# Another order of the work on three engines in the loop over pairs

### What is the reference?

```python
x = x + conv11x11_depthwise(group_norm(x, 32))        # kernels built from 4 points
t = to_tokens(x)                                      # 16 x 256 tokens x 96 channels
qkv = layer_norm(t) @ w_attn                          # 6 heads of 16
q, k = rope(q), rope(k)                               # x*cos + partner*sin
t = t + softmax(causal(q @ k.T) / 4) @ v @ w_proj
h = gelu(quantise(layer_norm(t) @ sign(W1).T + b1))   # sign of W minus its group's mean
t = t + quantise(h @ sign(W2).T + b2)
```

### What does the change do?

In the step over pairs, GpSimd does both sines ahead of the two third parts. ScalarE applies layer norm ahead of the copy-out of the second image, and does group norm of a later pair ahead of the cast of the first parts. VectorE weighs the next pair after the cosine and the second parts of the older image, and does both rotations ahead of the second parts of the first image. The instructions are the same, and so are the waits in front of each. The code ahead of and behind the loops is not changed.

```diff
@@ gpsimd, step_a @@
                 if n0 >= 2:
                     sines(i, n0 - 2, 0)
+                    sines(i, n0 - 2, 1)
                 if n0 >= 3:
                     third(i, n0 - 3, 1)
                 if n0 >= 2:
-                    sines(i, n0 - 2, 1)
                     third(i, n0 - 2, 0)
@@ scalar, step_a @@
+                if n0 >= 1:
+                    ln_apply(i, n0 - 1)
                 if n0 >= 2:
                     qkv_out(i, n0 - 2, 1)
-                if n0 >= 1:
-                    ln_apply(i, n0 - 1)
                 if n0 >= 3:
                     second_cast(i, n0 - 3, 1)
-                if n0 >= 2:
-                    first_parts(i, n0 - 2, 0)
                 if n0 == 2:
                     act.wait_ge(s_gshift, 3)
                 if n0 + 2 < PAIRS and n0 >= 1:
                     normalise(i, n0 + 2)
+                if n0 >= 2:
+                    first_parts(i, n0 - 2, 0)
                 if n0 >= 1:
                     ln_out(i, n0 - 1)
@@ vector, step_a @@
                 if n0 >= 1:
                     add_conv(i, n0 - 1)
                     ln_stats(i, n0 - 1)
-                if n0 + 1 < PAIRS:
-                    weigh(i, n0 + 1)
                 if n0 >= 2:
                     cosines(i, n0 - 2, 0)
                 if n0 >= 3:
                     second_parts(i, n0 - 3, 1)
+                if n0 + 1 < PAIRS:
+                    weigh(i, n0 + 1)
                 if n0 >= 2:
                     rotate(i, n0 - 2, 0)
-                if n0 >= 2:
                     cosines(i, n0 - 2, 1)
+                    rotate(i, n0 - 2, 1)
                     second_parts(i, n0 - 2, 0)
-                    rotate(i, n0 - 2, 1)
```

### What did one profiled run look like?

One profiled execution on the slowest core, in us unless ns is written; L12 is line 12 of the kernel. 1 busy time (PEld: TensorE's weight loads), 2 busy tenths in 40 slices (PEclk: granted clock), 3 DMA queues, 4 the chain that ended last, 5 costly groups with the idle time before them and its releaser, 6 DMA issues.

```text
span 274.1 us, 5405 instructions
## 1 busy us (share of the span) xinstructions
PE 229.6 (84%) x1814; PEld 171.9 (63%) x1814; DVE 196.1 (72%) x516; ACT 140.4 (51%) x324; POOL 103.5 (38%) x123
## 2 busy tenths in 40 slices
PE   6487496987977986788999999799899779999990
PEld 5367485876876874556887777578765425555450
DVE  3858648758758878667887776756385768988966
ACT  1331326557555546276686567656767406145260
POOL 2201124474474555454345323474446253110102
PEclk9759979999999999999999999999999799999996
DMA  4951501101149699313455654430000000101103
GB/s 119 257 164 51 170 10 54 41 17 54 37 87 117 118 120 123 30 31 93 98 93 112 105 90 90 99 78 1 4 0 4 0 2 0 43 0 44 45 0 100
DMA packets 28797, 18.52 MB, mean 68 GB/s; under 512 B 3837, under 2 KB 28130, under 8 KB 28770
## 3 DMA queue, kind: packets, MB, share of 16 engines
q1 hardware_dynamic: 27168, 16.89, 32.4%
q10 hardware_dynamic: 1602, 1.29, 2.0%
HBM read 4.26 MB, written 1.57 MB: 21 GB/s over the span
## 4 chain that ended last, share of the span: by engine, by line
PE 47%; DVE 11%; issue 6%; POOL 4%; ACT 3%; DVEq 0%; POOLq 0%; ACTq 0%
PE bank L1621 7%; PE bank L1741 7%; PE bank L1564 6%; PE bank L1499 5%; DVE nmax L1065 4%; PE bank L1502 3%; PE bank L1532 3%; PE bank L1567 3%; PE bank L1589 2%; PE bank L1513 1%; PE bank L1605 1%; POOL parts L490 1%; PE bank L1534 1%; DVE qr_ring L997 1%; PE bank L1762 1%
## 5 line engine op out<-in xcount | busy, mean ns | idle before, releaser
L1065 DVE TENSOR_REDUCE nmax<-bank 128x3 f32<-128x384 f32 x64 | 45.4, 751 | 21.4 <-PE bank L1502 21.3
L712 ACT ACTIVATE pt_ring<-bank 128x384 f32<-128x384 f32 x96 | 41.9, 490 | 16.4 <-PE bank L1534 15.7
L520 POOL TENSOR_SCALAR_AFFINE_SELECT pt_ring<-pt_ring 128x512 f32<-128x512 f32 x48 | 31.2, 652 | 48.9 <-ACT pt_ring L712 48.6
L1499 PE MATMUL bank<-stack 96*128 96x128 bf16 x192 | 31.0, 247 | 3.9 <-DVE nmax L1065 2.4
L490 POOL TENSOR_TENSOR parts<-rest_ring,parts 96x512 bf16<-96x512 f32 x16 | 20.5, 1282 | 29.1 <-ACT parts L644 29.1
L1502 PE MATMUL bank<-mask,ident 128*128 128x128 bf16 x192 | 30.9, 219 | 0.0
L1399 PE MATMUL bank<-xs_ring,toep 128*128 128x192 f32 x144 | 28.1, 342 | 1.2 <-DVE xs_ring L930 1.2
L1399 PEld LDWEIGHTS bank<-xs_ring,toep 128*128 128x128 f32 x144 | 25.3, 200 | 2.8 <-issue 2.1
L1499 PEld LDWEIGHTS bank<-stack 96*128 96x128 bf16 x192 | 18.4, 98 | 10.1 <-issue 6.4
L1741 PE MATMUL bank<-parts,w_b 128*96 128x512 f32 (+1 forms) x60 | 23.1, 492 | 1.5 <-issue 1.3
L1532 PE MATMUL bank<-stack 97*128 97x256 bf16 x96 | 23.0, 274 | 1.5 <-ACT pt_ring L712 1.2
(11 more groups left out here) (157 smaller groups left out, 499.2 us busy)
## 6 DMA issues: line engine op xcount, KB each, us to landing
stack<-parts SPq DMA_DIRECT2D x96, 96.0 KB, 3.6
pt_ring<-xs_ring SPq DMA_DIRECT2D x14, 120.0 KB, 2.3
tok<-in_x_tok SPq DMA_DIRECT2D x4, 384.0 KB, 7.7
out<-xs_ring SPq DMA_DIRECT2D x4, 288.0 KB, 2.6
stack<-in_x ACTq DMA_DIRECT2D x2, 384.0 KB, 8.5
stack<-nmax_t SPq DMA_DIRECT2D x32, 1.5 KB
pt_ring<-xs_ring SPq DMA_DIRECT2D x14, 36.0 KB, 1.9
stack<-in_x SPq DMA_DIRECT2D x2, 192.0 KB, 4.4
```

The lines of the kernel that those rows point to most:

```text
L520: nc.gpsimd.affine_select(out=v, in_=v, compare_op=ALU.is_ge, fill=0.0, base=0, pattern=[[0, 2], [0, 2], [1, P]], channel_multiplier=-1).t ...
L712: nc.scalar.activation(pt_ring[:, b % 2, h, :], bank[:, 3 + h % 2, 0:T + P], ACT.Exp, scale=float(HD) ** -0.5).then_inc(s_exp, 1)
L1065: last = nc.vector.tensor_reduce(nmax[:, b % 2, k:k + 3], bank[:, 0:3, first:first + (t + 1) * P], op=ALU.max, axis=AX.X, negate=True)
L1499: nc.tensor.matmul(bank[:, h % 3, first:first + size], stack[0:KROWS, slot, h, 0, t * P:(t + 1) * P], stack[0:KROWS, slot, h, 1, 0:size], ...
```

### What were the times without the change?

| | |
|---|---|
| time before, median of 2 runs | 276.02 us (275.79 to 276.25) |
| the profiled execution: its time, its span | 275.83 us, 274.1 us |
| TensorE matmuls busy | 229.6 us (84%) |
| VectorE busy | 196.1 us (72%) |
| ScalarE busy | 140.4 us (51%) |
| GpSimd busy | 103.5 us (38%) |
| chain that ended last: TensorE, VectorE, GpSimd, ScalarE | 47%, 11%, 4%, 3% |

### Did it help?

New time over old: 0.9898, so faster.

The changed kernel takes 274.39 us (median of 15 runs, 272.12 to 277.69), against 276.43 us for the kernel before on the same chips. The ratio is 0.9898, with a 95% interval of 0.9865 to 0.993. Executions that lie over 1.5% above the fastest of their kernel count as slow, and ratios are of the others; the medians given are of all runs. So the medians differ by 2.0 us, and by the ratio the change is faster by 1.0%, about 2.8 us, where 8 us were forecast.

The account below looks back on a forecast made before the run. TensorE was taken to set the pace in the loop over pairs; four steady pairs saving 1.7 us each (6.8) plus about 1 from the first give 8 us off 276.0, so 268.0 us, range 265.8 to 271.5.

Parts of the forecast that it names:

- the forecast's sum: Loop over pairs: four steady pairs at 1.7 us give 6.8 us, the first pair about 1; together 8 us off 276.0.
- two waits per pair: TensorE in the loop: 0.57 us ahead of the first rotated half's transposes, 1.25 us ahead of the second's, about 1.8 together.
- The first wait of 0.57 us: Ahead of the first transposes: VectorE's cosine and second part fill its 1.48 us gap, so the first rotation starts about 1 us earlier.
- The second sine: On GpSimd, behind a 1.50 us third part; put first, it waits only for its own copy-out, some 3 us earlier.
- The estimate of a pair without other hindrance, 8.7 us: Loop over pairs: each steady pair was to fall from 10.4 to about 8.7 us.
- perhaps 0.1 us of wait stays: Bank 7, second transposes: cast and subtraction end about 2.0 us after the first transposes start, against about 2.0 us of TensorE work.
- The rival that was named: Sync queue's joins and part loads lag shorter pairs; gain handed back ahead of the scores, near 275 us; within 2% had 0.12.

### Why the prediction of 268 us was wrong

**The main cause of the measured gain.** The new order removed part of TensorE's waits ahead of the transposes of the rotated q and k. Those waits summed to 9.6 us from 38 to 91 us in the kernel before and to 4.2 us in the changed one. A pair fell from 10.41 to 9.61 us. Four steady pairs give 3.2 us and the first pair gives 1.0 us, 10.88 us before and 9.89 after. That is 4.2 us in the loop, where the forecast's sum had 8. About 2.8 us of it stand in the times (ratio 0.9898). The early second sine is worth 0.26 us of the 0.8 us, since with GpSimd's old order alone put back a pair took 9.87 us. ScalarE's new order shortened nothing, since with its old order put back a pair took 9.41 us. VectorE's new order was not reversed by itself.

**What was right.** TensorE set the pace with two waits per pair, and both causes were real. The first wait of 0.57 us went in full, as VectorE filled its idle 1.48 us and its first rotation began 3.7 us into the pair in place of 4.8. The second sine stopped being what the second rotation waited for. The estimate of a pair without other hindrance, 8.7 us, was right to 0.03 us: with the older image's third part on GpSimd held back until the second rotation, a pair took 8.67 us. That kernel also bears out the sum of 8 us for the loop. From the third pair to the last it took 44.87 us against 52.51 before, 7.6 us less.

**The step that failed.** The prediction took each operation at the length it had in the old order ("Nothing is added; the work is the same"), let the cast and the second parts follow directly, 2.0 us from the start of the first transposes, and concluded that "perhaps 0.1 us of wait stays" ahead of the second. It did not ask what would now run side by side. In the new order GpSimd's second sine runs beside VectorE's first rotation, and GpSimd's third part beside VectorE's second cosine. The rotation went from 0.83 to 1.37 us and the cosine from 0.55 to 1.51 us. Both stand ahead of the second transposes. The second parts ended 2.9 us after the start of the first transposes (64.20 to 67.11), so a wait of 1.00 us stayed instead of 0.1 us, and a steady pair gave 0.8 us where the sum had 1.7. This is shown and not only argued: one added wait that moves the third part behind the second rotation brought the cosine back to 0.54 us, the wait in a steady pair to nothing, and the pair from 9.61 to 8.67 us. The rotation stayed at 1.36 us there, so it was the stretched cosine that kept the wait. Swapping the second parts and the second rotation instead left the cosine at 1.52 us and a pair at 9.37 us. So bank 7, the one PSUM bank that takes the transposes of both images in turn, was the place where the wait showed, and the stretched work in front of it the cause.

A sign of this stood in the trace of the kernel before. The third part at 75.44 us, which began 0.07 us after a cosine of VectorE, took 1.50 us. The next one, which began at 78.83 us when VectorE's rotation had ended, took 1.16 us:

```profile
75.37 0.55 DVE L955 TENSOR_TENSOR rc_ring<-qk_ring,cst 128x384 f32<-128x384 f32 x1
...
78.83 1.16 POOL L490 TENSOR_TENSOR parts<-rest_ring,parts 96x512 bf16<-96x512 f32 x1 [0.93 <-ACT parts L644]
```

The Trainium skill has this rule, in its page "SBUF — State Buffer", section "Who interferes with whom": VectorE and GpSimd share one pair of ports to SBUF under an exclusive lock, a `tensor_tensor` with both inputs in SBUF contends with a GpSimd operation that reads SBUF, and whichever starts first keeps it. The traces agree. The cosine and the rotation read two SBUF operands and were stretched. The second parts, with one operand in PSUM, took 0.69 us beside a third part in the kernel that holds it back, and 0.68 us elsewhere. The weighing, which reads PSUM too, kept 1.95 us for its four products beside a sine. Who starts first decides as well. With ScalarE's old order put back alone, the third part started at 74.01 us, after the cosine's start at 73.82. The cosine kept 0.55 us and the rotation behind it took 1.61 us.

**The rival that was named.** The one way to lose the gain that was named was that the joins and part loads on the sync queue would not keep up, and hand it back ahead of the scores, near 275 us. The measured 274.39 us lies near that by chance. The mechanism exists, but in the changed kernel it cost little: the wait for the first row of maxima (each head's largest scores, which the first scores with maxima need) grew from 0.25 to 0.66 us. With the third part held back and pairs of 8.67 us it took most of the further gain. Counted from the third pair, the last pair started 3.45 us earlier than in the changed kernel, but the row of maxima stood behind 36 part loads. These began 7.0 us into the sixth pair in both kernels and took 30 to 31 us until the row. TensorE waited 2.94 us and then ran 4 us at a granted clock of 0.53 to 0.61. The time was 274.02 us (ratio 0.9884), no better than the changed kernel. With the row also stored ahead of the last 12 loads the wait and the slow spell were gone and the time was 270.89 us (ratio 0.9775, interval 0.9653 to 0.9896; the fastest run took 268.86 us). With the row stored early but the third part not held, the ratio was 0.992. So the sum of 8 us needed two things that the change did not bring, VectorE's cosine undisturbed and the row of maxima early. With both, the first scores came 7.7 us earlier, counted from the third pair, and the profiled span, that of the fastest of four runs, was 7.1 us below that of the kernel before (267.0 against 274.1). By the ratio the whole gain is 6.2 us, with a wide interval. The range of 265.8 to 271.5 us left room for neither the stretching nor the late row.

**What stays open.** Of the 4.2 us gained in the loop, about 0.4 us were lost ahead of the scores. Another 0.9 us is missing in the rest of the profiled execution (161.9 us from the first scores with maxima to the end, against 161.0 before). The granted clock was 0.67 between 175 and 180 us there, where the kernel before had 1.00. Whether that comes from the change or from the execution was not tested. The profiled execution also reached its third pair 1.4 us later than the one before and ran the start of that pair at half clock, where the order of the work is the same. The eight profiled executions reached that pair between 37.91 and 40.50 us. The gain of 1.0 us in the first pair carries this uncertainty too: the same loop took 10.13 us there, in place of 9.89, in the kernel with only the rows of maxima early.

### What carries over to other kernels?

When two engines are reordered so that their work overlaps more, price each operation with what will run beside it and not at its old length. An operation that takes longer in one place of the old trace than in another is a sign of it. On VectorE and GpSimd, look first for operations with two SBUF inputs, and keep GpSimd's uncritical work away from VectorE's critical ones. When a loop gets shorter, look for the work behind it that hangs on something else: here a tiny store stood behind 30 us of bulk loads on one queue. A wait that was 0.25 us before was 2.94 us once the pairs were short.

### What did the runs show that was not expected?

- GpSimd's third part took 1.15 us alone and 1.75 us when it started while VectorE's rotation worked on two SBUF operands, so the delay goes both ways. In a pair VectorE was busy 9.04 us where it was 7.49 us, with the same work.
- In three kernels TensorE waited long at the first scores with maxima: 1.88 us (second parts ahead of the second rotation), 2.43 us (ScalarE's old order) and 2.94 us (third part held). During the wait or right behind it the granted clock fell to 0.5, and it stayed there for some 3.5 to 7 us. In the three with waits of 0.25, 0.46 and 0.66 us at the same place it stayed at 1.00. These rows are from the kernel with the second parts first (window and width in us, then busy of PE, PEld, DVE, ACT and POOL, PEclk, DMA share, GB/s):

```profile
109.00:111.00 2.00, 0.86 (x12) 0.60 (x9) 1.10 (x2) 0.27 (x1) 1.65 (x2) 0.96 0.59 54
111.00:113.00 2.00, 1.26 (x10) 1.10 (x11) 0.32 (x1) 0.69 (x2) 0.45 (x1) 0.50 0.00 1
113.00:115.00 2.00, 2.00 (x12) 1.58 (x11) 0.83 (x2) 0.18 (x1) 0.64 (x1) 0.50 0.00 0
```

- So in those three traces the wait went together with slower matmuls behind it, and where the early row removed the wait of 2.94 us, the low clock was gone too. This may be part of why three kernels with clearly different pairs (8.67, 9.37 and 9.41 us) all came out at 273.7 to 274.0 us. It is not shown, because the kernel with pairs of 9.87 us and no such spell came out at 274.18 us, no further off than the times can tell.
